# Re-ordering the first slots and the end of a two-layer decoder kernel

### What is the reference?

```python
q  = _ln(fp8_linear(ln(x), wq))    # 8 groups of 2 heads of 128; qx likewise with wqx
k, v = fp8_linear(ln(x), wk), fp8_linear(ln(x), wv)        # k is layer-normed
core = softmax(q @ k.T * scale) @ v                        # per sequence and group
xout = softmax(qx @ kx.T * scale) @ vx                     # keys, values from the context
x = x + einsum(fp8(clip(concat(core, xout) / proj_smooth)), wproj) * scales
...
probs = softmax(xt @ w_router); topk_p, topk_idx = top_k(probs, 4)
basis = silu(xt @ w_gate) * (xt @ w_up)                    # 8 blocks of 128
mixed = sum over experts of coeff * mix[topk_idx] @ basis
x = x + mixed @ w_down + (silu(xt @ sg) * (xt @ su)) @ sd
```

### Which lines change?

- Slot 1, VectorE: the low parts of the weights are made ahead of the normalising of the second half.
- Slot 2, VectorE: the heads are normalised and the maxima taken ahead of the rounding of kind index 1 (before: rounding, maxima, normalising).
- Slot 3: the last kind (index 3) is scaled on ScalarE in slot 3 (before: slot 2), and rounded on VectorE after the maxima. The DMAs of item 1's probabilities wait for that scaling, since they write to a tile that it reads.
- Slot 4: TensorE multiplies the pair values of both token tiles at the end of the projection; ScalarE copies them accordingly.
- Slots from 4 on that lead no group and bring no weights to split: the addition of an item's output comes ahead of the layout of the second side of the probabilities.
- The end: the first half's coefficients are turned ahead of the last averages and used behind them; the output of the item before the last is multiplied ahead of a basis block; VectorE quantises the last item ahead of that block's product and takes the moments and normalises the second half ahead of later products; the second half's coefficients are formed ahead of block (0, 3) and turned ahead of the mixed values, and ScalarE's exponentials for them come a block earlier.

No arithmetic is added or removed.

```diff
--- before.py
+++ after.py
@@ -234,6 +234,7 @@
         led = self.projects and self.g % 2 == 0
         self.turns_early = n >= 4 and not led and all(w == 4 for _, w in self.weights)
         self.splits_early = n >= 4 and not led and not self.turns_early
+        self.adds_early = n >= 4 and not led
 
 
 SLOTS = [Slot(n) for n in range(ITEMS + 4)]
@@ -304,18 +305,19 @@
     shared(0)
     plan_slot(f, SLOTS[ITEMS + 1])
     basis(0, 0)
-    take(("coefT", 0), ("coef", 0))
+    take(("coefT", 0))
     for side, bank in enumerate((5, 6)):
         f.plan(bank, ("slot", ITEMS + 2, OUT + side))
+    take(("coef", 0))
+    f.plan(FILL_BANKS[ADD], ("slot", ITEMS + 2, ADD))
     basis(0, 1)
-    for n in (ITEMS + 2, ITEMS + 3):
-        f.plan(FILL_BANKS[ADD], ("slot", n, ADD))
+    f.plan(FILL_BANKS[ADD], ("slot", ITEMS + 3, ADD))
     basis(0, 2)
     take(("xT", "M", 1, 0), ("xT", "M", 1, 1), ("route", 1))
     down(0)
     basis(0, 3)
     basis(1, 0)
-    take(("mixedT", 0), ("coefT", 1), ("coef", 1))
+    take(("coefT", 1), ("mixedT", 0), ("coef", 1))
     for t in range(1, HT):
         basis(1, t)
     shared(1)
@@ -579,6 +581,8 @@
                     item = o.n - 2
                     if item >= 2:
                         fills.wait_full(sp, ("slot", o.n - 1, OUT + 1))
+                    if item == 1:
+                        sp.wait_ge(scaled_kind, 2 * len(KINDS) * KD)
                     sp.wait_ge(probs_laid, 2 * item + 2)
                     for i in range(BLOCKS):
                         for j in range(BLOCKS):
@@ -878,7 +882,7 @@
                 def project_item(o, t):
                     b, par = o.s, o.g % 2
 
-                    def product(bank, at, kind):
+                    def product(bank, at, kind, t=t):
                         hi, lo, cols = head_weights(kind, o.g)
                         if t == 0 and o.n in (0, 4):
                             pe.wait_ge(split_kind, o.n + KIND_ORDER.index(kind) + 1)
@@ -889,10 +893,10 @@
                                                  start=k == 0 and m == 0, stop=k == KD - 1 and m == 1)
                         return last
 
-                    def pair_values():
+                    def pair_values(t):
                         name = ("Z", o.n)
                         bank = fills.bank(name) if t else fills.claim(pe, name)
-                        last = product(bank, t * W_WIDTH, 3)
+                        last = product(bank, t * W_WIDTH, 3, t)
                         if t:
                             fills.filled(last, name)
 
@@ -904,8 +908,8 @@
                     if o.leads:
                         last = product(bank, W_WIDTH, 2)
                     fills.filled(last, name)
-                    if o.leads and t == 1:
-                        pair_values()
+                    if o.leads and t == 1 and o.n != 4:
+                        pair_values(1)
                     name = ("proj", o.n, 2 * t + 1)
                     bank = fills.claim(pe, name)
                     product(bank, 0, 1)
@@ -913,8 +917,11 @@
                         last = pe.matmul(c.ps[:, bank, 256:512], c.ctxT[:, b, k, t * P:(t + 1) * P], c.w_x[par][:, k, :],
                                          start=k == 0, stop=k == KD - 1)
                     fills.filled(last, name)
-                    if o.leads and t == 0:
-                        pair_values()
+                    if o.leads and t == 0 and o.n != 4:
+                        pair_values(0)
+                    if t == 1 and o.n == 4:
+                        pair_values(0)
+                        pair_values(1)
 
                 def turn_item_heads(o):
 
@@ -1030,14 +1037,16 @@
                                              w[:, k, i // 2 * 512:(i // 2 + 1) * 512], start=k == 0, stop=k == KD - 1)
                         fills.filled(last, name)
 
-                def mix_coef(h):
+                def turn_coef(h):
                     pe.wait_ge(coef_ready, h + 1)
                     name = ("coefT", h)
                     bank = fills.claim(pe, name)
                     for t in range(HT):
                         last = pe.transpose(c.ps[:, bank, t * P:(t + 1) * P], coef[h][:, t, :], c.ident[:])
                     fills.filled(last, name)
-                    fills.wait_drained(pe, name)
+
+                def mix_coef(h):
+                    fills.wait_drained(pe, ("coefT", h))
                     name = ("coef", h)
                     bank = fills.claim(pe, name)
                     for t in range(HT):
@@ -1133,10 +1142,11 @@
                 mix_shared(0)
                 visit(last_turn)
                 mix_basis(0, 0)
+                turn_coef(0)
+                average_item(last_average)
                 mix_coef(0)
-                average_item(last_average)
+                output_item(last_average)
                 mix_basis(0, 1)
-                output_item(last_average)
                 output_item(last_output)
                 mix_basis(0, 2)
                 turn_tokens("M", 1, m_xn[1], normed_count("M"))
@@ -1144,6 +1154,7 @@
                 mix_down(0)
                 mix_basis(0, 3)
                 mix_basis(1, 0)
+                turn_coef(1)
                 turn_mixed(0)
                 mix_coef(1)
                 mix_out(0)
@@ -1293,15 +1304,20 @@
                                                   accum_out=c.head_sum[:, t, at + h:at + h + 1])
                         return bank, last
 
-                    bank, last = square_heads(0, 3, 4 if o.leads else 2)
-                    last.then_inc(proj_read, 1)
-                    if o.leads and t == 1:
+                    def take_pair_values():
                         name = ("Z", o.n)
                         bank = fills.wait_full(act, name)
                         fills.drain(act.activation(c.values[:, o.s].rearrange("p t g n -> p (t g n)"), c.ps[:, bank, :],
                                                    ACT.Copy), name)
+
+                    bank, last = square_heads(0, 3, 4 if o.leads else 2)
+                    last.then_inc(proj_read, 1)
+                    if o.leads and t == 1 and o.n != 4:
+                        take_pair_values()
                     bank, last = square_heads(1, 0, 3)
                     act.activation(c.values_x[:, o.n % 4, t, :], c.ps[:, bank, 3 * HD:4 * HD], ACT.Copy).then_inc(proj_read, 1)
+                    if t == 1 and o.n == 4:
+                        take_pair_values()
 
                 def take_item_heads(o):
                     for j, dst, what in ((HEADS_T, c.qT[:, 0], "qln"), (HEADS_T + 2, c.qT[:, 1], "qxln")):
@@ -1370,6 +1386,7 @@
                         scale_kind(1, 1)
                     if o.n == 2:
                         scale_kind(1, 2)
+                    if o.n == 3:
                         scale_kind(1, 3)
                     if o.averages:
                         take_item_average(o)
@@ -1493,11 +1510,11 @@
                 mix_basis(0, 2)
                 mix_tokens(1)
                 mix_route(1)
+                mix_exps(1)
                 mix_basis(0, 3)
-                mix_exps(1)
                 mix_basis(1, 0)
+                mix_copy(("coefT", 1), coefT[1])
                 mix_copy(("mixedT", 0), mixedT[0])
-                mix_copy(("coefT", 1), coefT[1])
                 mix_basis(1, 1)
                 mix_basis(1, 2)
                 mix_basis(1, 3)
@@ -1805,13 +1822,14 @@
                         next_weights(o, slice(2, 3))
                         return
                     if o.n == 1:
+                        next_weights(o)
                         normalise("Q1", 1, x[1], xn[1], None)
                         take_moments("Q2", 1, xn[1])
                     if o.turns:
                         invert_sums(o, 0)
                     if o.outputs:
                         quantise_item(o)
-                    if o.n < 4 or o.splits_early:
+                    if 1 < o.n < 4 or o.splits_early:
                         next_weights(o)
                     if o.n == 1:
                         normalise("Q2", 1, xn[1], twice[1], normed[1])
@@ -1820,20 +1838,15 @@
                         invert_sums(o, 1)
                     if o.weights and o.n >= 4 and not o.splits_early:
                         next_weights(o)
-                    if o.outputs and o.splits_early:
+                    if o.outputs and o.adds_early:
                         add_item(o)
                     if o.n == 3:
                         clamp(1, 2)
                         round_kind(1, 2)
                     if o.turns:
                         lay_item_probs(o, 1)
-                    if o.outputs and not o.splits_early:
+                    if o.outputs and not o.adds_early:
                         add_item(o)
-                    if o.n == 2:
-                        clamp(1, 1)
-                        round_kind(1, 1)
-                        item_max(o, 0)
-                        item_max(o, 1)
```

(21 more changed lines are left out.)

### Where does the old version spend its time?

One profiled execution on the slowest core, in us unless ns is written; L12 is line 12 of the kernel. 1 busy time (PEld: TensorE's weight loads), 2 busy tenths in 40 slices (PEclk: granted clock), 3 DMA queues, 4 the chain that ended last, 5 costly groups with the idle time before them and its releaser, 6 DMA issues.

```text
span 958.0 us, 15313 instructions
## 1 busy us (share of the span) xinstructions
PE 880.2 (92%) x4998; PEld 655.2 (68%) x4998; DVE 706.3 (74%) x1557; ACT 564.5 (59%) x2045; POOL 133.4 (14%) x186
## 2 busy tenths in 40 slices
PE   5989999999978879999999999999999999895897
PEld 3647566657657658787878788878787877543554
DVE  3682554656787788888889888798879898966543
ACT  3551324565564758787777778787777785620311
POOL 3001020200102212112121212121212121000000
PEclk9998999999999989999999999999999999997989
DMA  7001000000101122242334332423332343310000
GB/s 226 1 0 55 1 0 1 2 1 1 57 1 56 32 79 67 78 111 61 94 100 105 97 95 53 108 75 76 95 75 77 80 125 108 86 45 0 1 22 22
DMA packets 63952, 56.76 MB, mean 59 GB/s; under 512 B 11073, under 2 KB 62850, under 8 KB 63874
## 3 DMA queue, kind: packets, MB, share of 16 engines
q1 hardware_dynamic: 63776, 55.76, 21.5%
q10 hardware_dynamic: 98, 0.03, 0.0%
HBM read 21.15 MB, written 1.05 MB: 23 GB/s over the span
## 4 chain that ended last, share of the span: by engine, by line
PE 68%; DVE 18%; issue 4%; ACT 4%; SPq 3%; DMA 1%; POOL 1%; DVEq 0%; ACTq 0%
PE ps L943 11%; PE ps L956 8%; PE ps L888 7%; PE ps L1029 5%; PE ps L971 4%; PE ps L913 4%; SPq L585 3%; PE ps L930 3%; PE ps L740 3%; PE ps L753 2%; PE ps L730 2%; PE ps L718 2%; DVE group_probs L1780 2%; PE ps L827 2%; PE ps L792 2%
## 5 line engine op out<-in xcount | busy, mean ns | idle before, releaser
L1345 ACT ACTIVATE group_probs<-ps,score_bias 128x256 f32<-128x256 f32 x256 | 117.4, 484 | 51.0 <-DVE score_bias L1769 51.0
L1769 DVE TENSOR_REDUCE score_bias<-ps 128x2 f32<-128x512 f32 x128 | 87.4, 691 | 44.9 <-PE ps L956 44.7
L956 PE MATMUL ps<-group_kT,group_qT 128*128 128x256 f32 x512 | 116.0, 379 | 0.6 <-ACT group_qT L1311 0.6
L956 PEld LDWEIGHTS ps<-group_kT,group_qT 128*128 128x128 f32 x512 | 97.0, 190 | 27.1 <-issue 9.6
L1292 ACT ACTIVATE group_squares<-ps 128x128 f32<-128x128 f32 x384 | 105.5, 344 | 12.3 <-PE ps L888 10.4
L1292 ACT ACTIVATION_READ_ACCUMULATOR group_squares<-ps 128x1 f32 x384 | 97.3, 277 | 0.0
L1333 ACT ACTIVATE group_cat_y<-ps,vec_inv 128x256 bf16<-128x256 f32 x128 | 53.7, 471 | 64.5 <-PE ps L943 61.5
L2121 POOL TENSOR_TENSOR head_rstd<-head_sum,minus_half 128x7 f32<-128x7 f32 (+1 forms) x64 | 85.6, 1337 | 5.3
L888 PE MATMUL ps<-group_w_hi,front_xq 128*128 128x256 f32 x256 | 75.3, 321 | 4.1 <-DVE group_heads L1749 4.1
L971 PE MATMUL ps<-group_wp_hi,group_cat 128*128 128x256 f32 x256 | 69.4, 308 | 5.0 <-DVE group_cat L116 5.0
L1780 DVE TENSOR_SCALAR group_probs<-group_probs,score_inv 128x256 f32<-128x256 f32 x256 | 72.7, 347 | 0.5
(11 more groups left out here) (296 smaller groups left out, 1998.9 us busy)
## 6 DMA issues: line engine op xcount, KB each, us to landing
second<-laid SPq DMA_DIRECT2D x256, 64.0 KB, 2.1
group_probsT<-front_quant SPq DMA_DIRECT2D x240, 64.0 KB, 2.1
group_raw_p<-in_L_xattn_wproj_dram SPq DMA_DIRECT2D x16, 256.0 KB, 3.3
group_raw_w<-in_L_xattn_wq_dram SPq DMA_DIRECT2D x8, 256.0 KB, 2.9
group_raw_w<-in_L_xattn_wqx_dram SPq DMA_DIRECT2D x8, 256.0 KB, 3.1
group_raw_w<-in_L_xattn_w_kv_x_dram SPq DMA_DIRECT2D x16, 128.0 KB, 3.1
x_all<-in_x_dram SPq DMA_DIRECT2D x2, 512.0 KB, 6.3
front_work<-in_ctx_dram SPq DMA_DIRECT2D x1, 1024.0 KB, 7.1
```

What stands on the lines that cost most here:

```text
L956: last = pe.matmul(c.ps[:, bank, t * S:(t + 1) * S], c.qT[:, side, h, t * P:(t + 1) * P], c.kT[:, side, :], start=True, stop=True)
L1345: last = act.activation(c.probs[:, side, h, t, :], c.ps[:, fills.bank(name), t * S:(t + 1) * S], ACT.Exp, bias=c.score_bias[:, i:i + 1], a ...
L1769: v.tensor_reduce(c.score_bias[:, i:i + 2], c.ps[:, bank, :].rearrange("p (t n) -> p t n", n=S), AX.X, ALU.max, negate=True).then_inc(nega ...
```

### How fast was the old version?

| | before |
|---|---|
| time, median of 3 runs | 955.91 us (953.92 to 959.26) |
| the profiled execution's own time | 960.15 us |
| its span in the profile | 958.0 us |
| TensorE matmul busy | 880.2 us (92%) |
| VectorE busy | 706.3 us (74%) |
| ScalarE busy | 564.5 us (59%) |
| chain that ended last | PE 68%, DVE 18%, issue 4%, ACT 4% |

### Did it help?

Change in run time: -2.9%.

The changed kernel takes 930.35 us (median of 4 runs, 924.31 to 931.75) against 957.59 us before (4 runs, 953.92 to 960.39). The ratio is 0.9706, 95% interval 0.9649 to 0.9762: 27 us are gone by the medians.

The account below looks back on a forecast made before the run. TensorE was taken to bound the kernel, busy for 92% of the span. From 955.9 us, 20 us at the end and 6 us in slots 1 to 4 were subtracted, giving 930 us, range 921 to 943.

Parts of the forecast that it names:

- The main cause: At the end of the kernel, TensorE's waits for VectorE and the lost clock behind them go: 20.8 us, less 1 us.
- three waits of TensorE for VectorE: At the end: 5.2 us for the normalised second half, 4.7 us for the coefficients, 4.0 us for the last quantised item.
- 6.9 us for the clock: At the end, clock lost after TensorE's waits: about 3.2 us and 3.7 us, to be won back.
- two low-clock stretches of the old trace: At the end: clock 0.77 over 24 us with 14.00 us busy, and 0.52 over 10 us with 7.68 us busy.
- VectorE's queue: At the end, VectorE's about 41 us of work fits narrowly beside TensorE's about 42 us.
- The early additions: In a few slots without new weights, adding an item's output earlier may hold up a layout, costing under 1 us.
- What it feared: In a few slots without new weights, the earlier addition may hold up a layout, under 1 us.
- The first slots: Slots 1 to 4, VectorE the limit (25.15 of 30 us busy): two TensorE waits should go, gaining 6 us.
- 6 us of about 10: Gain counted in slots 1 to 4, since the rounding only moves later, into slots where VectorE has some slack.
- 4.1 us for normalised heads: TensorE's wait in slots 1 to 4, expected to go because normalising and maxima now precede the 3.3 us rounding.
- 3.4 us for a bank: TensorE's wait in slots 1 to 4 for a bank the exponentials hold, expected to go with pair values last in slot 4.

### Why was the prediction right, and where it was not?

**The main cause was named rightly.** The time fell from 957.59 to 930.35 us, forecast 930 with a range of 921 to 943, and most of it comes from the end, where TensorE no longer waits for VectorE. With the new order of the end alone on the old kernel the time was 935.23 us against 955.89 us, 21 us of the 27. The prediction had 20 us, from three waits of TensorE for VectorE (5.2, 4.7 and 4.0 us) and the clock lost behind them.

**Waits and clock, not waits alone.** Three moves make the new end: the second half's coefficients are formed earlier, the second half is normalised earlier, and the output of the item before the last is multiplied earlier. Each was undone singly in the changed kernel, which then took 935.76, 936.91 and 935.77 us instead of 930.35. Waits of 4.5, 5.3 and 4.1 us came back, 13.9 us together, and in the traces the end grew by 6.6, 8.2 and 6.5 us, 21.3 us together. The remaining 7.4 us are mostly the clock: the same matmuls right behind the waits took 2.7, 3.7 and 2.7 us longer than in the changed kernel, 9.1 us, and against that stand two short waits of 0.5 us that went; 0.7 us stay unexplained. Behind the 4.1 us wait the granted clock was 0.50, the lower level (1.2 GHz), over 3.8 us, and 16 matmuls took 3.75 us that take 1.91 us at 1.00. In the changed kernel no wait at the end is over 1.5 us and the clock stays at 1.00. The prediction had 6.9 us for the clock, from the busy time in two low-clock stretches of the old trace times the missing share; it left out a third (24 us at 0.93, 20.89 us of them busy), worth 1.5 us by the same working. The Trainium skill, "TensorE: Matmul & The Clock Gate", Part 1, says that the clock has two states, 1.2 GHz when idle and 2.4 GHz when busy; the 0.50 and 1.00 here agree. A mean such as the 0.77 over 24 us of the old end is read as a stretch that holds both; 3.8 us of it show 0.50.

**VectorE's queue did fit.** The prediction put about 41 us of VectorE's work beside 42 us of TensorE's and called the fit narrow. It is less narrow: in the changed kernel, over the 41.4 us from 844.6 to 886.0 us, at whose end the second half's coefficients are turned, VectorE is busy for 33.0 us and TensorE for 40.0. TensorE's one new wait for VectorE there is 0.5 us. The coefficients are formed by 878.9 us and turned from 884.9 us, so 6 us of slack are left.

**The early additions were taken for a cost, and are a gain.** The prediction said that adding an item's output ahead of the second layout of the probabilities costs under 1 us. Alone on the old kernel it saved 2.5 us by the medians (953.39 against 955.89 us) and 3.6 us by the ratio (0.9962, interval 0.9943 to 0.9982). The step that failed: it looked at what the addition delays (the layout and its DMAs) and not at what the late addition held up. That was PSUM bank 4, which the second half of the next average needs; the trace of the kernel before has five waits for it, 5.0 us in all, which the prediction does not name. What it feared shows too, but is smaller than the gain: waits for the DMAs grew from 2.4 to 4.0 us.

**The first slots were overrated.** The prediction counted 6 us of about 10 there. The new order of slots 1 to 4 alone took 954.95 us against 955.89 us (ratio 0.9994, interval 0.9981 to 1.0008); the profiles give 1.7 us. The waits that it named, 4.1 us for normalised heads and 3.4 us for a bank, did go. But the prediction had itself said that VectorE is the limit there, and then counted TensorE's waits as the gain. VectorE's work from the start of these slots to the average of slot 5 is the same (70.3 us in the old order, 70.5 us in the new), so only VectorE's idle time could be won, some 17 us of 87.05 to 87.97 us. It waited 7.9 us less for GpSimd and ScalarE, and lost 5.1 us of that again: 2.8 us more of waits for TensorE's scores, and 2.3 us for the 16 DMAs of the item before, which leave SyncE one every 0.64 us. The stretch became 85.20 to 85.60 us. TensorE then waited in other places: 2.5 us for normalised tokens, 2.1 us for a rounded kind, 2.0 us for the quantised output. With these its clock did not rise either: over the stretch, without the 16 matmuls ahead of it, the mean is 0.92 to 0.94 in either order.

**The errors cancelled.** Some 4 to 5 us too many in the first slots, about 4 us missing at the early additions: the total was close by luck as well as by the end.

### What carries over to other kernels?

Where TensorE waits several microseconds for another engine, price the wait with the low clock behind it: here 13.9 us of waits were worth 21.3 us. All of it was won by order alone, twice by moving what TensorE waits for ahead of other work in VectorE's list, and once by moving a multiplication ahead of a basis block in TensorE's. Where another engine is full, do not count TensorE's waits as the gain of a re-ordering: count that engine's idle time in the stretch, since the waits otherwise mostly change their names. And when a step is moved in an engine's queue, ask which PSUM bank or tile it gives back, and who waits for that, before asking what it delays.

### What was not expected of the hardware?

The work ahead of the slots is the same in all eight kernels, yet its last 16 matmuls started between 288.39 and 295.53 us of the span and took 5.41 us in two profiles (granted clock 0.68 and 0.69) and 3.72 us in six (1.00). Single profiles of two kernels thus differ by several microseconds before the change begins to act; stretches have to be measured from a common start. Why the start varies was not followed up.

SyncE's 16 DMAs for one item leave one after another, as the chain of waits of the kernel with the new order of slots 1 to 4 alone shows (start, length, what):

```profile
334.86 0.04 issue
334.90 0.60 SPq L588
335.50 0.04 issue
335.54 2.07 DMA group_probsT<-laid
```

With 0.64 us for each and 2.07 us for the last to land, the tile that they read stays taken for 12 us after it is laid (325.81 to 337.61 us), which an earlier VectorE ran into.
